# Two chains of a diagonal LSTM from step 72 instead of 104, with one wait less and other spare TensorE columns

**Profile.** The page is one execution under the profiler, slowest core; times in us unless marked ns, Lnnn a source line. Parts: engine busy times, 40 slices in busy tenths (PEclk is TensorE's granted clock), DMA queues, the critical chain, the costliest instruction groups (busy, mean ns, idle before and its releaser), DMA issues.

```text
span 1356.4 us, 17987 instructions; the slowest of 8 cores (1343.5 to 1356.4 us)
## 1 busy us (share of the span) xinstructions
PE 1127.2 (83%) x6068; PEld 688.5 (51%) x6068; DVE 714.6 (53%) x2554; ACT 536.0 (40%) x1672; POOL 441.8 (33%) x412
## 2 busy tenths in 40 slices
PE   0199999463679999996999888789999999999992
PEld 0033333133453444332665555578887777766661
DVE  4345322265472655222444444567677777777772
ACT  0022222141725241221333333356666666665661
POOL 0111120000451101120273855445455444444432
PEclk9999999677788999998899999999999999998996
DMA  9999799597975444783799330030400402203004
GB/s 187 210 273 269 161 305 322 128 270 144 214 153 127 113 125 117 183 201 94 118 198 195 50 51 12 5 58 1 63 1 2 63 1 32 32 1 60 4 1 62
DMA packets 267212, 156.16 MB, mean 115 GB/s; under 512 B 158928, under 2 KB 258832, under 8 KB 267088
## 3 DMA queue, kind: packets, MB, share of 16 engines
q1 hardware_dynamic: 210096, 85.66, 33.0%
q10 hardware_dynamic: 46656, 35.27, 10.1%
q0 software_dynamic: 10368, 34.09, 9.5%
HBM read 70.30 MB, written 50.33 MB: 89 GB/s over the span
## 4 chain that ended last, share of the span: by engine, by line
PE 32%; DVE 9%; ACT 7%; issue 2%; POOL 0%; DMA 0%; SPq 0%; DVEq 0%; POOLq 0%
PE sums_ls L1237 15%; PE sums_ls L1193 9%; PE vals_ls L1158 8%; DVE hid_ls L1372 4%; ACT vals_ls L1285 4%; DVE vals_ls L1352 2%; DVE ig_ls L1357 2%; ACT vals_ls L1293 2%; DVE cell_ls L1362 2%; ACT hid_ls L1298 1%; ACT gate_ls L1289 1%; POOL chunk_ls L1432 0%; DMA st_ls<-stats 0%; DVE wx L1344 0%; DVE hid_ls L1375 0%
## 5 line engine op out<-in xcount | busy, mean ns | idle before, releaser
L360 PE MATMUL cps_l<-xb_l,wf_l 128*64 128x512 f32 x744 | 335.3, 605 | 0.0
L1237 PEld LDWEIGHTS sums_ls<-hid_ls,wh 128*128 128x128 f32 x1632 | 220.0, 193 | 173.8 <-DVE hid_ls L1372 67.9
L1237 PE MATMUL sums_ls<-hid_ls,wh 128*128 128x76 f32 (+28 forms) x1632 | 267.6, 287 | 45.5 <-DVE hid_ls L1372 24.9
L1158 PE MATMUL vals_ls<-ones_ls,wh 128*128 128x288 f32 (+11 forms) x816 | 257.1, 419 | 6.7 <-POOL ones_ls L1416 6.7
L1432 POOL TENSOR_SCALAR chunk_ls<-hid_ls 64x512 f32<-64x512 f32 (+15 forms) x98 | 135.9, 1386 | 341.1 <-DVE hid_ls L1372 172.0
L1193 PE MATMUL sums_ls<-img_ls,wx 128*128 128x104 f32 (+32 forms) x1036 | 229.3, 337 | 4.8 <-ACT vals_ls L1285 4.8
L508 ACT ACTIVATE oc_l<-cps_l,nb_l 128x512 f32<-128x512 f32 x128 | 87.7, 687 | 304.5 <-PE cps_l L360 240.4
L1285 ACT ACTIVATE vals_ls<-sums_ls,bias 128x76 f32<-128x76 f32 (+28 forms) x408 | 124.2, 304 | 201.7 <-PE sums_ls L1237 199.4
L1372 DVE SCALAR_TENSOR_TENSOR hid_ls<-gate_ls,vals_ls 64x93 f32<-64x93 f32 (+28 forms) x664 | 153.2, 231 | 81.3 <-ACT vals_ls L1293 77.8
L358 PE MATMUL cps_l<-xa,wf_l 128*64 128x512 f32 x384 | 179.5, 617 | 9.7 <-issue 9.3
L685 DVE BATCH_NORM_STATS2 ost_l<-oc_l 128x6 f32<-128x512 f32 x128 | 82.2, 684 | 176.8 <-ACT oc_l L508 176.2
(11 more groups left out here) (160 smaller groups left out, 902.5 us busy)
## 6 DMA issues: line engine op xcount, KB each, us to landing
x<-oc_l ACTq DMA_DIRECT2D x252, 128.0 KB, 2.9
xb_l<-xa POOLq DMA_DIRECT2D x64, 258.0 KB, 4.1
xb_l<-xa_l POOLq DMA_DIRECT2D x64, 258.0 KB, 4.0
out_dram<-chunk_ls SPq DMA_DIRECT2D x30, 512.0 KB, 9.5
img_ls<-x SPq DMA_DIRECT2D x16, 896.0 KB, 18.7
xa<-in_x_dram SPq DMA_DIRECT2D x32, 256.0 KB, 12.1
xa_l<-in_x_dram SPq DMA_DIRECT2D x32, 256.0 KB, 12.9
xa<-x SPq DMA_DIRECT2D x8, 1024.0 KB, 28.9
```

The lines of the kernel that those rows point to most:

```text
L360: ins = nc.tensor.matmul(cps[2 * C:P, b], wf[u][:, dw], copy_b[:, :, dw:dw + W], **f)
L1158: nc.tensor.matmul(spare[:, 0:n], tile(wh, 1), ones[:].rearrange("p r w -> p (r w)")[:, 0:n], start=True, stop=True)
L1237: nc.tensor.matmul(to[k], tile(wh, k), hid[:, (t - 1) % RING, r0:r1], start=False, stop=True, skip_group_check=True).then_inc(sums_ready[k ...
```

**Timings so far.**

| what | value |
|---|---|
| times of 3 runs | 1362.20, 1360.94, 1418.85 us |
| profiled execution | 1358.18 us, span 1356.4 us (the 8 cores 1343.5 to 1356.4) |
| TensorE matmul / VectorE / ScalarE busy | 83% / 53% / 40% of the span |
| one chain, 81 rows: from step to step | 2.42 us (825.49 to 827.91) |
| one chain, 24 steps from step 80 to step 104 | 62.25 us (832.98 to 895.23) |
| two chains of 60 and 53 rows | 2.48 us (897.80 to 900.28) |
| two chains of 76 and 77 rows, two steps | 2.61 and 2.82 us (1010.18, 1012.79, 1015.61) |
| two chains of 92 and 101 rows | 2.81 us (1117.34, 1120.15, 1122.96) |
| two chains of 124 and 117 rows | 2.96 us (1264.92 to 1267.88) |
| first chain into step 128, where the border moves, and the next two | 3.84, 3.12, 3.22 us (954.67, 958.51, 961.63, 964.85) |

**Task.**

```python
x = x + _L0_conv_ref(_gn(x), L0_conv_weight)            # 3x3 convolution
x = x + _L1_conv_ref(_gn(x), L1_conv_weights1, ...)     # 16x16 Fourier modes
x = x + _L2_conv_ref(_gn(x), L2_conv_w1, ...)           # per-image 3x3 kernels
x = x + _L3_conv_ref(_gn(x), L3_conv_W2, ...)           # this one:

skewed = zeros(b, c, h, 2 * w - 1).at[:, :, rows[:, None], cols].set(x)  # row r moved right by r
i2s = einsum('oc,bchy->bohy', W2, skewed) + b2
xs = moveaxis(i2s[:, :, :, :w], 3, 0)
def step(carry, xt):
    pc, ph = carry
    ph_shift = pad(ph, one row on top)[:, :, :-1]
    g = xt + einsum('oc,bch->boh', W1_prev, ph_shift) + einsum('oc,bch->boh', W1_cur, ph) + b1
    o, f, i = sigmoid(g[:, :bo]), sigmoid(g[:, bo:2*bo]), sigmoid(g[:, 2*bo:3*bo])
    gg = tanh(g[:, 3*bo:])
    nc = f * pc + i * gg
    nh = o * tanh(nc)
    return (nc, nh), nh
```

**Change tried.**

`ALONE` goes from 104 to 72, so that steps 72 to 103 run as two chains too, with a border move at step 96. The second chain's recurrent products wait only for `high_ready[1]`; TensorE has by then passed the first chain's wait for `high_ready[0]` of the same step. Spare columns come from a table by step and parity: `before` stands ahead of the first chain's recurrent products, `between` ahead of the second's; where the border moves `before` is 512.

```diff
-ALONE = 104
+ALONE = 72
...
                         pe.wait_ge(cleared, 3)
+                elif c == 1:
+
+                    pe.wait_ge(high_ready[1], t - ALONE)
                 else:
                     pe.wait_ge(high_ready[0], t - ALONE)
-                    if c == 1 or border(t) > border(t - 1):
+                    if border(t) > border(t - 1):
                         pe.wait_ge(high_ready[1], t - ALONE)
                 for k in range(2):
                     nc.tensor.matmul(to[k], tile(wh, k), hid[:, (t - 1) % RING, r0:r1],
                                      start=False, stop=True, skip_group_check=True).then_inc(sums_ready[k][c], 1)
+
+            def spare_columns(t):
+
+                if t < 4 * PART:
+                    return (192, 352) if t % 2 else (320, 128)
+                if t < 176:
+                    return (96, 288) if t % 2 else (256, 0)
+                if t < 208:
+                    return (0, 288) if t % 2 else (128, 0)
+                return (0, 256) if t % 2 else (0, 0)
...
                 (_, a0, a1), (_, b0, b1) = chains(t)
+                before, between = spare_columns(t)
+                if border(t) > border(t - 1):
+
+                    before = 512
                 if t == ALONE or t % 2:
                     for k in range(2):
                         input_sums(0, t, k)
-                    if t < PART * 4:
-                        ahead(128)
+                    ahead(before)
                 if t % 2 == 0:
-                    ahead(224 if t < PART * 4 else 192 if t < 176 else 96 if t < 208 else 0)
+                    ahead(before)
                     input_sums(1, t, 0)
                 hidden_sums(double(0, t), 0, t, a0, a1)
                 if t % 2 == 0:
                     input_sums(1, t, 1)
-                    ahead(224 if t < PART * 4 else 192 if t < 176 else 96 if t < 208 else 0)
-                else:
-                    ahead(352 if t < 208 else 288)
+                ahead(between)
                 hidden_sums(double(1, t), 1, t, b0, b1)
```

**Outcome.** The edit saved 1.1% of the run time.

The changed kernel takes 1343.7 us (median; 1343.3 to 1345.5), the kernel before 1361.6 us, 17.9 us less. The ratio, in which runs slowed by one die (such as the 1418.85 us before) do not count, is 0.9888 with a 95% interval of 0.9869 to 0.9907, which is 15.2 us less (12.7 to 17.8). The profiled execution took 1343.27 us.

A forecast was written before the change was run, and what follows sets the result against it. The prediction took step length to bound the last stage, where each step waits for the one before. Savings of 3 + 11.5 + 3.5 = 18 us, less 1 us, gave 1362 - 17 = 1345 us, range 1334 to 1357.

The forecast's parts named there:

- The second chain paces both: Two-chain steps: ScalarE takes the second chain's first gates before the first chain's cell, so its products pace both; 11.5 us.
- two causes: Second chain's late weight load: one wait less returns some 0.05 us; in even steps of 128 to 175, spare columns delay it.
- that term: Earlier second-chain products: 6 us in 128 to 175, 2 up to 207, 2.5 after, 1 ahead of 128; 11.5 us.
- the one for 128 to 175: Steps 128 to 175, where input sums and 192 spare columns delay even-step loads: 48 steps x 0.13 = 6 us saved.
- The deduction of 1 us: Spare columns that now stand ahead of the first chain were to cost 1 us, taken off the 18 us gain.
- The border moves: Moves at 128, 160 and 224: idle TensorE and lower clock cost 4.4 us; 512 columns inside the wait save 3.5 us.
- Steps 72 to 103: Two chains instead of one: about 2.38 to 2.48 us per step against 2.61, saving 3 us.
- The way to end slower: From step 128 on, fewer spare columns let the clock fall more often: thirty dips of 1.1 us, 33 us, giving 1378 us.

**Why the prediction was right.**

**Main cause.** The recurrent stage from step 72 on became 17.4 us shorter (515.0 to 497.7 us, all steps added up, median core). That is the gain: the whole time fell by 17.9 us between the medians (1361.6 to 1343.7), and by 15.2 us (12.7 to 17.8) by the ratio of 0.9888. No engine does less work; each step waits less. The parts: 8.0 us in the ordinary steps from 132 on and 1.2 us in 104 to 128, both because the second chain's products start earlier; 4.4 us in the four-step stretches from the border moves, 3.5 of it TensorE's clock and 0.9 the shorter step; 3.7 us in steps 72 to 103.

**The second chain paces both: right.** The prediction said that ScalarE's order makes the first chain wait for the second's products, so that a late weight load lengthens the step. It named two causes, and both are there. In the changed kernel with only the second wait put back, the load started 0.12 us behind its hidden state instead of 0.05, and all steps together took 6.3 us longer. In the changed kernel with only the old spare columns put back, the load was 0.25 us late in even steps around 138, the step took 2.74 instead of 2.54 us, and the sum grew by 7.6 us. In the ordinary steps from 132 on (321.8 us before) the single wait put into the kernel before gave 3.9 us, and the changed kernel, which has the new columns too, took another 4.2 less: about half and half.

The Trainium skill's page "Perfetto Trace Analysis", section "Identifying Dependency Chains", says that instructions waiting on several engines may have a semaphore instruction inserted ahead of them for the additional condition. The trace agrees: with two waits such an instruction of 0.05 us stands ahead of each load of the second chain, with one it does not, and the load starts 0.07 us later with it. The condition that could be dropped had long been met; what costs is that the late one then stands in an instruction of its own.

**The size of that term: a little high.** Predicted 11.5 us, less 1 us for the spare columns that now stand ahead of the first chain; measured 1.2 + 8.0 = 9.2 us, and 10.1 with the 0.9 us of shorter steps in the move stretches, which the prediction counted here. The step that was mis-sized is the one for 128 to 175: 6 us from 48 steps at 0.13 us. Eight of the 48 are move steps, and the other 40 gained about 4 us, 0.10 each (2.97 in 132 to 160, about 1.0 in 164 to 176). The other stretches were 2 us predicted and 1.9 measured for 176 to 207 (without the move), 2.5 and 2.2 for the steps from 208, 1 and 1.2 ahead of 128. The deduction of 1 us was hardly wanted: with 96 columns more ahead of the first chain, odd step 139 went from 2.55 to 2.52 us, and only in 104 to 128 did the new columns lengthen the odd steps, by 0.01 us.

**The border moves: right, and worth as much or more.** Predicted were 3.5 of 4.4 us, counted on the slowest core. On that core the clock had cost just that (1.05 us behind 128, 1.06 behind 160, 2.3 around 224), and all of it came back, since the clock fell at no move on any core. At the median core it had cost 3.5 us: with the 512 columns alone, in the kernel before, the four stretches went from 48.0 to 44.5 us and no dip was left. The wait itself stayed: the step into 128 took 3.82 us before and 3.80 after.

**Steps 72 to 103: right.** Predicted 3 us, from 2.61 us for the single chain against an estimated 2.38 to 2.48 for two; measured 3.7. The 24 steps from 80 were to take 59.5 us and took 59.4. With the two chains from 104 again, in the changed kernel, the sum grew by 4.0 us. Of the 3.7 us, 1.6 rest on the new columns: two chains with the old columns took 79.9 us there, against 78.3 with the new and 82.0 with one chain.

**The way to end slower: in part a live danger, which the change itself shuts out.** The prediction feared that fewer spare columns let the clock fall more often. In the changed kernel without the 512 columns it fell only behind moves: on all 8 cores at 192 and 224, where the kernel before had shown it on 5 of 8 each, but on 1 core instead of 4 at 128, so 23 times instead of 20 over the four moves. Once it stayed down for 37 us, which cost 14.4 us. With the 512 columns it never fell behind step 72, on no core of the traces of five different kernels.

The Trainium skill's page "TensorE: Matmul & The Clock Gate", section "HAM oscillation — how this bites in real kernels", prices throttled time at one half of it. By that rule an estimate for the 37 us is about 19 us; the measured 14.4 us decide. A step here is only partly TensorE's time, which would explain the difference; no run tested it.

**The sum.** 3 + 10.5 + 3.5 = 17 us were predicted, 3.7 + 9.2 + 4.4 = 17.3 us (rounded) were found in the traces. The total came closer than its terms: 1.3 us too much in the steps, 1.6 us too little in the two others. That the two nearly cancel is luck. The parts overlap, too: taken out of the changed kernel one at a time, the single wait, the new columns, the 512 columns and the earlier chains were worth 6.3, 7.6, 3.2 and 4.0 us, more than the whole together.

**What to carry to other kernels.**

Where two dependent chains share engines in a fixed order, measure from the moment a value is written to the start of the instruction that needs it, for each chain and each parity of step. 0.05 us is the floor seen here; 0.12 was a needless second wait and 0.20 to 0.25 filler work in the way, and over 184 steps either was worth more (6.3 and 7.6 us) than running two chains 32 steps earlier (4.0 us).

Put filler work that keeps a clock up into the waits that exist anyway, in the amount that each wait can hold, and not in equal doses ahead of products that are due. Here the two belong together: with the small doses cut and the large ones left out, the clock fell on every core at the two last moves.

**What the runs showed of the hardware that was not expected.**

A second wait is not free even where its semaphore has long been met: it puts an instruction of 0.05 us on TensorE ahead of the weight load, which then starts 0.07 us later, 6.3 us in the whole kernel. The row of the load calls this idle time "issue".

A loss of the clock can outlive its cause by far. Behind one border wait the granted clock fell to 0.50 (1.2 GHz) and stayed there for some 37 us, while the profile shows TensorE busy the whole time; behind most other such waits, with the same work, it was back within 3 to 7 us (one profiled execution of the kernel without the 512 columns). What separates the two cases was not found.

Taking out one wait also made the clock fall less often: with it alone in the kernel before, no core lost clock at the move of step 224, where 5 of 8 had, and over the four moves 9 of 32 did instead of 20. That could be chance in part, as each kernel has one trace, and it stays open.
